# Moving an indirect scatter within GpSimd's step in a fused attention and mixture-of-experts kernel

## The chip, the cores and the metric

The kernel runs on one core of a Trainium2 chip. Five engines work side by side and meet only at semaphores: TensorE (PE, with its weight loads PEld), VectorE (DVE), ScalarE (ACT), GpSimd (POOL) and SyncE (SP, which here only issues DMAs). Each engine takes its instructions in the order in which they are written. The metric is the device time of one execution in microseconds (us). Three runs of the kernel before gave 5396.56 to 5398.93, median 5396.99 us.

## The reference

Eight images of 64x64 positions with 64 channels pass a batch norm, a depthwise 3x3 convolution and a linear layer; 128 text tokens are appended, which makes 4224 tokens a batch. Then, all in float32:

```
h = concatenate([tok(x), txt])                    # (8, 4224, 64)
h = h + attn(layernorm(h))    # one head, softmax(QK/8 + bias), bias = sum of beta*cos(2 pi |i-j| / T)
z = layernorm(h)
logits = z @ gate_w + gate_b ; top 2 of 16 experts, their softmax as weights
moe = sum over the two of  w * (relu(z @ w1 + b1) @ w2 + b2)
h = h + (layernorm(z + moe) * gamma + beta)
```

## The kernel before, in words

After the convolution stage (`tokenise`, to about 390 us) the function `attend` works in steps. A batch has 33 tiles of 128 tokens; three tiles make a chunk, 11 chunks a batch, so there are 88 steps `n`, in batches `b` of 11 (`c` counts the step within its batch). In each step every engine runs its own function `step(a)`, written by hand as one list of work on several chunks:

- The attention of chunk `n`. PE goes through 17 units of two tiles in nine pairs: it makes the scores, ACT takes their exponential (`exponential(n, u)`), PE weighs the values with them (`weigh`). Between these PE makes the products for the row maxima of chunk `n+1` (`tops`), which DVE reduces (`reduce`, L1661).
- The routing of chunk `n-1`. DVE takes its mean (`token_mean`), POOL centres and squares it (`token_stats`, L987 and L991), DVE sums the squares behind its fifth reduction (`token_variance`, L1719), POOL makes the normed tokens `z` (`token_norm`, L997 and L1003). PE turns `z` and makes the gate's logits, DVE finds the two best experts and, at the very end of the step, the rows in a DRAM buffer where each token goes (`own_rows`; the row numbers are written into `z` at L1766). ACT rounds `z` into the tile `z_rows` (`token_high`, L1196), behind the exponential of unit 10; POOL writes the low half of `z_rows` (`token_low`, L1009).
- The scatter of chunk `n-2`. POOL issues six indirect DMAs (`scatter`, L1020), one for each of three tiles and two experts, which write the rows of `z_rows` into DRAM. There is one tile `z_rows`. So ACT's `token_high(n-1)` waits until the rows of chunk `n-2` have landed (semaphore `scattered`), and so does `own_rows(n-1)`.
- The experts of the batch before, three "trios" of tiles in each step from `c = 2` on, in batches from 1 on: PE turns the tiles (L1437), ACT rounds them (`round_tiles`, `halves`, L1205), PE makes the hidden layer (`hidden_layer`, L1445 and L1446), ACT the relu, PE the output layer (L1453), DVE adds the bias (`add_bias`, `y_slot`, L1797). The second trio's `round_tiles` stands on ACT behind `token_high` and the exponential of unit 11.
- In batches from 2 on (`back`) the result of a chunk two batches earlier: POOL fetches its rows with six indirect DMAs (`pick`, L1031), DVE weighs and adds them (`combine`, L1817), POOL finishes the layer norm (`output_stats`, `output_norm`).
- Up to batch 6 (`prep`) the keys and values of the next batch: POOL centres, squares and scales a chunk (`centre`, `square`, `scale`), copies it to the values (`copy_values`, L940), PE turns it (L1303).

POOL's list in a step of the kernel before is: copy of the next query's extra rows (`next_extra_rows`, L949; it waits for DVE's `shift_row` at the end of the step before), `token_stats`, centre and square, `token_norm`, copies of the next query (`extra_rows`, `high_rows`), `pick`, rstd and scale, `copy_values`, `scatter(n-2)`, `output_stats`, `token_low`, `output_norm`. In batch 0 the scatter starts with step 2; there are 86 steps with one, and two more scatters behind the last step. The batches have no experts in steps `c = 0` and `1`, and batches 0 and 1 no `pick`; batch 7 prepares no keys. SP's list (weights, tiles, tables, results) and the order of ACT, PE and DVE do not change.

Of the kernel before, what the change touches and what calls it, by code (L numbers as in the profile page):

```python
# [56 lines left out]
TRIOS = 27  # L57
# [5 lines left out]
FILLS = 16 * -(-PARITY // SLOTS)  # L63
# [48 lines left out]
def stand_alone(eng, passed):  # L112


    eng.sem_inc(passed, 1)
# [380 lines left out]
def attend(nc, d, weights, residual, mean, rstd, eye, scratch, out):  # L496
# [8 lines left out]
    with ExitStack() as ctx:  # L505
# [3 lines left out]
        def sem(name):  # L509
            return ctx.enter_context(nc.semaphore(name))  # L510
# [111 lines left out]
        S = {n: sem(n) for n in names}  # L622
# [78 lines left out]
        CHUNK_ROWS = 16 * 2 * CHUNK_TILES  # L701
# [213 lines left out]
        def _(pool):  # L915
# [3 lines left out]
            def centre(j, c):  # L919

                nc.gpsimd.tensor_tensor(centred[:], residual[:, ds(j * CHUNK_TILES, CHUNK_TILES), :],
                                        whole(mean[:, ds(c * CHUNK_TILES, CHUNK_TILES)]),
                                        ALU.subtract).then_inc(S["x_centred"], 1)
                pool.wait_ge(S["x_centred"], j + 1)

            def square():

                nc.gpsimd.tensor_tensor(squared[:], centred[:], centred[:], ALU.mult).then_inc(S["m_sq"], 1)

            def scale(j, c, slot=0, before=1):  # L930
                pool.wait_ge(S["t_ready"], j + 3 - before)
                stand_alone(pool, S["pool_passed"])
                nc.gpsimd.tensor_tensor(normed[:, slot], centred[:], whole(rstd[:, ds(c * CHUNK_TILES, CHUNK_TILES)]),
                                        ALU.mult).then_inc(S["x_ready"], 1)
                pool.wait_ge(S["x_ready"], j + 2)

            def copy_values(j, p, c):

                stand_alone(pool, S["pool_passed"])
                nc.gpsimd.tensor_copy(values[:, p, ds(c * CHUNK_TILES, CHUNK_TILES), 0:CH - 1],  # L940
                                      normed[:, 0, :, 0:CH - 1]).then_inc(S["v_ready"], 1)

            def next_extra_rows(r, prepared):

                pool.wait_ge(S["wave_in"], 16 * r + 16)
                pool.wait_ge(S["v_ready"], prepared + 2)
                pool.wait_ge(S["row_used"], r + 1)
                stand_alone(pool, S["pool_passed"])
                nc.gpsimd.tensor_copy(next_q[E0:E1, :], waves[E0:E1, :]).then_inc(S["ext_ready"], 1)  # L949
                pool.wait_ge(S["ext_ready"], 2 * r + 1)  # L950

            def extra_rows(r):

                nc.gpsimd.tensor_copy(query1[E0:E1, ds((r % 2) * CHUNK, CHUNK)],
                                      waves[E0:E1, :]).then_inc(S["ext_ready"], 1)

            def high_rows(r):
                pool.wait_ge(S["ext_ready"], 2 * r + 2)
                pool.wait_ge(S["g_high"], r + 1)
                stand_alone(pool, S["pool_passed"])  # L960
                for to in (query1, query2):
                    nc.gpsimd.tensor_copy(to[0:CH, ds((r % 2) * CHUNK, CHUNK)],
                                          next_q[0:CH, :]).then_inc(S["q_copied"], 1)
# [20 lines left out]
            def token_stats(r):  # L984
                pool.wait_ge(S["r_dve"], r * R_OPS + 2)
                stand_alone(pool, S["pool_passed"])
                nc.gpsimd.tensor_tensor(r_cent[:], residual[:, ds(r * CHUNK_TILES, CHUNK_TILES), :], whole(r_mean[:]),  # L987
                                        ALU.subtract).then_inc(S["r_centred"], 1)
                pool.wait_ge(S["r_centred"], r + 1)
                stand_alone(pool, S["pool_passed"])  # L990
                nc.gpsimd.tensor_tensor(r_sq[:], r_cent[:], r_cent[:], ALU.mult).then_inc(S["r_squared"], 1)  # L991
                pool.wait_ge(S["r_squared"], r + 1)

            def token_norm(r):
                pool.wait_ge(S["r_dve"], r * R_OPS + R_STATS)
                stand_alone(pool, S["pool_passed"])
                nc.gpsimd.tensor_tensor(r_rstd[:], r_var[:], half[:], ALU.pow).then_inc(S["r_rooted"], 1)  # L997
                pool.wait_ge(S["r_rooted"], r + 1)
                pool.wait_ge(S["z_turned"], r + 1)
                pool.wait_ge(S["z_high"], r + 1)  # L1000
                pool.wait_ge(S["z_kept"], 16 * r + 16)
                stand_alone(pool, S["pool_passed"])
                nc.gpsimd.tensor_tensor(z[:, :, 0:CH], r_cent[:], whole(r_rstd[:]), ALU.mult).then_inc(S["z_ready"], 1)  # L1003
                pool.wait_ge(S["z_ready"], r + 1)
# [9 lines left out]
            def scatter(r):  # L1014
                pool.wait_ge(S["r_dve"], r * R_OPS + R_ROWS)
                stand_alone(pool, S["pool_passed"])
                for t in range(CHUNK_TILES):
                    for k in range(2):
                        at = z[:, t, CH + 2 + k:CH + 3 + k].bitcast(U32)
                        nc.gpsimd.indirect_dma_start(scratch.rows, bass.IndirectOffsetOnAxis(ap=at, axis=0),  # L1020
                                                     z_rows[:, t, :], None).then_inc(S["scattered"], 16)

            def pick(m, b, p):
                pool.wait_ge(S["found"], m * FOUND + FOUND)
                pool.wait_ge(S["y_dve"], m * Y_OPS + 1)
                pool.wait_ge(S["y_kept"], (b + 1) * TRIOS * 16 + 16)
                stand_alone(pool, S["pool_passed"])
                for t in range(CHUNK_TILES):
                    for k in range(2):
                        at = row_at[:, 2 * t + k:2 * t + k + 1]  # L1030
                        nc.gpsimd.indirect_dma_start(picked[:, t, k, :], None, scratch.outputs[p],  # L1031
                                                     bass.IndirectOffsetOnAxis(ap=at, axis=0)).then_inc(S["picked_in"], 16)
# [28 lines left out]
            def step(a):  # L1061
                n = a.n
                if a.nxt:
                    next_extra_rows(n + 1, n + CHUNKS if a.prep else STEPS)
                if a.route:
                    token_stats(n - 1)
                if a.prep:
                    pool.wait_ge(S["m_mean"], n + 1)
                    stand_alone(pool, S["pool_passed"])
                    centre(n + CHUNKS, a.c)  # L1070
                    square()
                    pool.wait_ge(S["m_sq"], n + 1)
                if a.route:
                    token_norm(n - 1)
                if a.nxt:
                    pool.wait_ge(S["pv_done"], n * UNITS + UNITS)
                    stand_alone(pool, S["pool_passed"])
                    extra_rows(n + 1)
                    high_rows(n + 1)
                if a.back:  # L1080
                    pick(a.read_back, a.b - 2, a.p)
                if a.prep:
                    pool.wait_ge(S["q_copied"], 2 * n + 4)
                    pool.wait_ge(S["m_var"], n + 1)
                    stand_alone(pool, S["pool_passed"])
                    nc.gpsimd.tensor_tensor(rstd[:, ds(a.c * CHUNK_TILES, CHUNK_TILES)], variance[:], half[:],
                                            ALU.pow).then_inc(S["m_pow"], 1)
                    pool.wait_ge(S["m_pow"], n + 1)
                    scale(n + CHUNKS, a.c)
                    copy_values(n + CHUNKS, 1 - a.p, a.c)  # L1090
                if a.scatter:
                    if isinstance(a.b, int) and a.b == 1 and isinstance(a.c, int) and a.c == 1:
                        pool.wait_ge(scratch.filled, FILLS)
                    if a.back and isinstance(a.c, int) and a.c == 1:
                        pool.wait_ge(S["turn_mm"], (a.b - 1) * TRIOS + 1)
                    scatter(n - 2)
                if a.back:
                    output_stats(a.read_back)
                if a.route:
                    token_low(n - 1)  # L1100
                if a.back:
                    output_norm(a.read_back)

            steps(pool, step)
            scatter(STEPS - 2)
            token_stats(STEPS - 1)
# [884 lines left out]
```

## Time and profile before

| | |
|---|---|
| median of three runs | 5396.99 us |
| the profiled execution | 5395.98 us, span 5393.5 us |
| PE busy | 3922.6 us (73%), mean granted clock 0.843 |
| PEld busy | 2716.0 us (50%) |
| DVE busy | 2734.9 us (51%) |
| POOL busy | 1997.1 us (37%) |
| ACT busy | 1654.9 us (31%) |
| L1020, six scatters a step | 528 instructions, 518.1 us |
| L1196 `z_rows` on ACT | 88 instructions, 31.8 us busy, 926.4 us idle before them |

Idle time in a group's line is the time for which its engine stood still just before it, with what ended the wait. Idle time of an engine costs something only when another engine, in the end PE here, waits for it; so the waits are read engine by engine and followed to PE. The granted clock is a share of 2.4 GHz: 1.00 is 2.4, 0.50 is 1.2 GHz. A stretch is given as start and end in us from the span's start.

### The profile page before, as it was taken

How to read it: one execution, taken by the hardware profiler on the slowest of the kernel's cores; microseconds unless marked ns; L12 is line 12 of the kernel's file. 1: busy time of each engine (PE TensorE's matmuls, PEld its weight loads, DVE VectorE, ACT ScalarE, POOL GpSimd, SP SyncE). 2: the span in 40 equal slices, each digit the busy share in tenths (PEclk: the TensorE clock that was granted, in tenths of full speed). 3: DMA queues.
4: the chain of work that ended last, by engine and by line, in shares of the span. 5: the costliest groups of instructions: out<-in, count | busy, mean ns of one | idle time of the engine just before them, and what ended most of it. 6: DMA issues, size and time to landing. Idle time of an engine off the chain costs nothing. (4 is left out here: it accounts for less than half of the span.)

```text
span 5393.5 us, 86721 instructions
## 1 busy us (share of the span) xinstructions
PE 3922.6 (73%) x20271; PEld 2716.0 (50%) x20271; DVE 2734.9 (51%) x7238; ACT 1654.9 (31%) x2688; POOL 1997.1 (37%) x2744
## 2 busy tenths in 40 slices
PE   3219888888878787877778777787878878888651
PEld 2205555565545554555545555555545555555451
DVE  8715555544545455544555545454554545454355
ACT  1013333333333332333323333333323333333200
POOL 1112223222344344443344434444343444443444
PEclk6659999899988888988888888888888888898755
DMA  9560000122112221222212221222212221222262
GB/s 328 163 215 7 12 12 13 49 64 63 48 44 64 62 66 29 63 65 64 54 37 66 64 64 35 57 68 61 62 34 66 64 62 39 62 69 67 67 168 64
DMA packets 495742, 372.21 MB, mean 69 GB/s; under 512 B 190622, under 2 KB 469718, under 8 KB 494806
## 3 DMA queue, kind: packets, MB, share of 16 engines
q1 hardware_dynamic: 440426, 222.27, 15.3%
q10 hardware_dynamic: 21344, 95.95, 5.0%
q0 software_dynamic: 33792, 51.97, 3.7%
q8 instruction: 66, 1.08, 0.1%
q14 instruction: 114, 0.93, 0.1%
HBM read 254.08 MB, written 156.85 MB: 76 GB/s over the span
## 5 line engine op out<-in xcount | busy, mean ns | idle before, releaser
L1661 DVE TENSOR_REDUCE maxima<-tops 128x1 f32<-128x512 f32 x2112 | 1390.0, 686 | 1603.3 <-PE tops L1320 1577.4
L1150 ACT ACTIVATE probs<-scores 128x768 f32<-128x768 f32 (+1 forms) x1496 | 1162.1, 791 | 1460.6 <-PE scores L1361 1440.6
L1359 PE MATMUL scores<-query,keys 100*128 (+1 forms) x2904 | 1063.1, 366 | 188.2 <-ACT probs L1150 187.5
L1372 PE MATMUL turned<-probs,values 128*64 128x384 f32 x5808 | 1174.4, 512 | 0.0
L1320 PE MATMUL tops<-keys,next_q 100*128 100x512 f32 (+1 forms) x2376 | 1032.3, 448 | 90.0 <-DVE maxima L1661 72.9
L1361 PE MATMUL scores<-query,keys 128*128 (+1 forms) x2904 | 1032.9, 356 | 0.0
L1359 PEld LDWEIGHTS scores<-query,keys 100*128 100x128 f32 x2904 | 593.5, 204 | 284.7 <-ACT probs L1150 247.1
L1445 PE MATMUL turned<-halves,w_slot 128*128 128x128 f32 x567 | 171.3, 325 | 669.2 <-ACT halves L1205 669.2
L1320 PEld LDWEIGHTS tops<-keys,next_q 100*128 100x128 f32 x2376 | 478.0, 207 | 356.4 <-DVE maxima L1661 233.7
L1361 PEld LDWEIGHTS scores<-query,keys 128*128 128x128 f32 x2904 | 588.9, 203 | 77.5
L1020 POOL DMA_INDIRECT token_rows<-z_rows,z x528 | 518.1, 981 | 191.4 <-issue 176.5
L1372 PEld LDWEIGHTS turned<-probs,values 128*64 128x64 f32 x5808 | 367.6, 139 | 417.5 <-issue 352.1
L1445 PEld LDWEIGHTS turned<-halves,w_slot 128*128 128x128 f32 x567 | 132.1, 233 | 747.4 <-issue 747.4
L1031 POOL DMA_INDIRECT picked<-expert_rows,row_at x396 | 383.3, 968 | 114.4 <-issue 113.5
L1037 POOL TENSOR_TENSOR y_cent<-y,y_mean 128x192 f32<-128x192 f32 x66 | 33.1, 501 | 838.4 <-DVE y_mean L1824 838.4
L1196 ACT ACTIVATE z_rows<-z 128x189 fp32r<-128x189 f32 x88 | 31.8, 361 | 926.4 <-DMA token_rows<-z_rows,z 926.4
L987 POOL TENSOR_TENSOR r_cent<-residual,r_mean 128x192 f32<-128x192 f32 x88 | 44.5, 506 | 498.9 <-DVE r_mean L1714 498.9
L997 POOL TENSOR_TENSOR r_rstd<-r_var,half_x 128x3 f32<-128x3 f32 x88 | 76.3, 867 | 326.4 <-DVE r_var L1720 326.4
L1453 PEld LDWEIGHTS turned<-w_slot,hidden 128*128 128x128 f32 x1134 | 167.2, 209 | 44.3 <-issue 37.7
L1122 POOL DMA_INDIRECT values<-expert_rows,values x132 | 126.3, 957 | 143.8 <-DVE values L1920 50.9
L949 POOL CAST next_q<-waves 36x384 fp32r<-36x384 f32 x88 | 44.2, 502 | 349.5 <-DVE query L1675 298.5
L1446 PE MATMUL turned<-halves,w_slot 128*128 128x128 f32 x567 | 169.4, 322 | 0.0
(203 smaller groups left out, 4352.6 us busy)
## 6 DMA issues: line engine op xcount, KB each, us to landing
w_slot<-expert_pack SPq DMA_DIRECT2D x567, 128.0 KB, 2.1
token_rows<-zero ACTq DMA_DIRECT2D x1, 38976.0 KB, 117.0
token_rows<-token_rows ACTq DMA_DIRECT2D x7, 5184.0 KB, 66.7
z_slot<-token_rows SPq DMA_DIRECT2D x567, 64.0 KB, 1.8
w_slot<-expert_pack SPq DMA_DIRECT2D x567, 64.0 KB
expert_rows<-y_slot SPq DMA_DIRECT2D x189, 96.0 KB
keys<-expert_pack ACTq DMA_DIRECT2D x81, 192.0 KB, 3.1
kept_tokens<-z SPq DMA_DIRECT2D x88, 102.0 KB, 2.4
```

The lines of the kernel that those rows point to most:

```text
L1020: nc.gpsimd.indirect_dma_start(scratch.rows, bass.IndirectOffsetOnAxis(ap=at, axis=0), z_rows[:, t, :], None).then_inc(S["scattered"], 16)
L1031: nc.gpsimd.indirect_dma_start(picked[:, t, k, :], None, scratch.outputs[p], bass.IndirectOffsetOnAxis(ap=at, axis=0)).then_inc(S["picked_ ...
L1122: nc.gpsimd.indirect_dma_start(last_picked[k][:, i // 2, i % 2, :], None, scratch.outputs[p], bass.IndirectOffsetOnAxis(ap=last_at[k][:, i ...
L1150: nc.scalar.activation(probs[:, prob_slot(u), 0:k, :], scores[score_slot(u)][:, 0:k, 0:CHUNK], ACT.Exp).then_inc(S["p_done"], 1)
L1320: mm = nc.tensor.matmul(tops[k % 2][:, to:to + n], next_q[0:E1, t * P:(t + 1) * P], keys1[0:E1, p * SEQ + a:p * SEQ + a + n], start=True, ...
L1359: nc.tensor.matmul(scores[score_slot(u)][:, i, 0:CHUNK], keys1[0:E1, cols], query1[0:E1, at], start=True, stop=False)
L1361: mm = nc.tensor.matmul(scores[score_slot(u)][:, i, 0:CHUNK], keys2[:, cols], query2[:, at], start=False, stop=True)
L1372: mm = nc.tensor.matmul(acc[i * CH:(i + 1) * CH, 0:CHUNK], values[:, p, t, :], probs[:, prob_slot(u), i, :], start=(u == 0), stop=(t >= TI ...
L1445: nc.tensor.matmul(misc[:, at], w_slot[:, j, 0:HIDDEN], halves[:, at], start=True, stop=False)
L1446: mm = nc.tensor.matmul(misc[:, at], w_slot[:, j, HIDDEN:2 * HIDDEN], halves[:, at], start=False, stop=True)
L1453: mm = nc.tensor.matmul(misc[:, j * CH:(j + 1) * CH], hidden[:, j * P:(j + 1) * P], w_slot[:, j, 2 * HIDDEN:2 * HIDDEN + CH].bitcast(F32), ...
L1661: ins = nc.vector.tensor_reduce(maxima[:, t, j:j + 1], tops[k % 2][:, :], AX.X, ALU.max)
```

## The change

In POOL's `step` the block that ends in `scatter(n - 2)`, with its two guards for the first use of the buffer, moves from behind `copy_values` to the place behind `next_extra_rows`, ahead of `token_stats`. In steps with a next chunk and a scatter a wait for `scattered` is added ahead of `extra_rows`: POOL goes on to the query's copies only when the six scatters of this step have landed. Nothing else changes.

```diff
                 if a.nxt:
                     next_extra_rows(n + 1, n + CHUNKS if a.prep else STEPS)
+                if a.scatter:
+                    if isinstance(a.b, int) and a.b == 1 and isinstance(a.c, int) and a.c == 1:
+                        pool.wait_ge(scratch.filled, FILLS)
+                    if a.back and isinstance(a.c, int) and a.c == 1:
+                        pool.wait_ge(S["turn_mm"], (a.b - 1) * TRIOS + 1)
+                    scatter(n - 2)
                 if a.route:
                     token_stats(n - 1)
...
                 if a.nxt:
                     pool.wait_ge(S["pv_done"], n * UNITS + UNITS)
+                    if a.scatter:
+                        pool.wait_ge(S["scattered"], (n - 1) * CHUNK_ROWS)
                     stand_alone(pool, S["pool_passed"])
                     extra_rows(n + 1)
...
                     copy_values(n + CHUNKS, 1 - a.p, a.c)
-                if a.scatter:
-                    if isinstance(a.b, int) and a.b == 1 and isinstance(a.c, int) and a.c == 1:
-                        pool.wait_ge(scratch.filled, FILLS)
-                    if a.back and isinstance(a.c, int) and a.c == 1:
-                        pool.wait_ge(S["turn_mm"], (a.b - 1) * TRIOS + 1)
-                    scatter(n - 2)
                 if a.back:
                     output_stats(a.read_back)
```

## Rows read from the trace of the kernel before

**Rows 1.** Waits, whole span: engine, line, waited for, us in total, times, longest

```profile
ACT z_rows L1196 <- DMA token_rows<-z_rows,z: 926.4, 86, 12.3
```

**Rows 2.** Waits of PE in four stretches: 482:925, 925:1449, 1449:4517, 4517:5090

```profile
PE scores L1359 <- ACT probs L1150: 62.2, 10, 6.6
...
PE turned L1445 <- ACT halves L1205: 72.5, 9, 10.5
...
PE turned L1445 <- ACT halves L1205: 515.9, 45, 11.8
PE scores L1359 <- ACT probs L1150: 103.7, 10, 10.7
...
PE turned L1445 <- ACT halves L1205: 80.8, 10, 9.0
PE scores L1359 <- ACT probs L1150: 15.5, 2, 7.8
```

**Rows 3.** Timeline of ACT, one middle step: start, length, instruction, idle before

```profile
2529.69 0.81 ACT L1150 ACTIVATE probs<-scores 128x768 f32<-128x768 f32 x1 [1.02 <-PE scores L1361]
2542.40 0.36 ACT L1196 ACTIVATE z_rows<-z 128x189 fp32r<-128x189 f32 x1 [11.89 <-DMA token_rows<-z_rows,z]
```

**Rows 4.** Timeline of PE, the same step

```profile
2530.99 1.51 PE L1372 MATMUL turned<-probs,values 128*64 128x384 f32 x8
2543.98 0.44 PE L1445 MATMUL turned<-halves,w_slot 128*128 128x128 f32 x1 [11.48 <-ACT halves L1205]
...
2551.31 0.52 PE L1303 MATMUL turned<-eye,normed 128*64 128x128 f32 x3
```

**Rows 5.** Stretches of it: length, busy time by engine, PEclk, DMA share, GB/s

```profile
2508.20:2531.00 22.80, 22.25 (x124) 15.32 (x123) 16.30 (x41) 9.33 (x15) 11.25 (x17) 1.00 0.27 68
...
2544.00:2548.60 4.60, 4.60 (x16) 4.33 (x17) 2.44 (x7) 1.24 (x2) 0.00 (x0) 0.51 0.28 86
```

**Rows 6.** Timeline of POOL, the same step

```profile
2508.21 0.51 POOL L949 CAST next_q<-waves 36x384 fp32r<-36x384 f32 x1 [0.85 <-POOL result L1056]
2513.09 0.51 POOL L987 TENSOR_TENSOR r_cent<-residual,r_mean 128x192 f32<-128x192 f32 x1 [4.38 <-DVE r_mean L1714]
...
2529.94 0.95 POOL L1031 DMA_INDIRECT picked<-expert_rows,row_at  x1 [0.30 <-issue]
...
2533.70 1.09 POOL L1020 DMA_INDIRECT token_rows<-z_rows,z  x1 [0.58 <-issue]
...
2540.16 0.95 POOL L1020 DMA_INDIRECT token_rows<-z_rows,z  x1 [0.31 <-issue]
```

**Rows 7.** The scatters of all steps: ns min/median/max; issue to landing

```profile
L1020 POOL DMA_INDIRECT token_rows<-z_rows,z x528: 954/959/1326, 507.5 to 5111.6; - x176
...
DMA to landing us min/median/max: 2.2/2.2/4.3
```

**Rows 8.** Timeline of DVE, the same middle step

```profile
2508.21 0.16 DVE L1766 CAST z<-place 128x6 uint32<-128x6 f32 x1 [0.22 <-DVE place L1762]
...
2518.89 0.34 DVE L1719 TENSOR_REDUCE r_squares<-r_sq 128x3 f32<-128x192 f32 x1
...
2546.06 0.69 DVE L1661 TENSOR_REDUCE maxima<-tops 128x1 f32<-128x512 f32 x1 [13.52 <-PE tops L1320]
...
2547.88 0.55 DVE L1817 TENSOR_TENSOR picked<-picked,z_back 128x384 f32<-128x384 f32 x1
...
2550.14 0.35 DVE L1797 TENSOR_TENSOR y_slot<-turned,w_slot 128x192 f32<-128x192 f32 x1
```

**Rows 9.** Timeline of ACT, batch 0: step 1 has no scatter, step 2 one

```profile
470.76 0.35 ACT L1196 ACTIVATE z_rows<-z 128x189 fp32r<-128x189 f32 x1
...
507.10 0.81 ACT L1150 ACTIVATE probs<-scores 128x768 f32<-128x768 f32 x1 [1.02 <-PE scores L1361]
```

**Rows 10.** Timeline of POOL: the copies that begin step 2 and step 11

```profile
482.81 0.50 POOL L949 CAST next_q<-waves 36x384 fp32r<-36x384 f32 x1 [10.93 <-DVE query L1675]
...
890.64 0.50 POOL L949 CAST next_q<-waves 36x384 fp32r<-36x384 f32 x1 [12.02 <-DVE query L1675]
```

## The prediction, as it stood before the result was known

> **What bounds the kernel now.** I read the list of waits first. Its third-longest entry is one semaphore: ACT stands still 926.4 us in 86 steps, each time ahead of `z_rows`, until the scatter of two chunks ago has landed [rows 1]. Idle time on ACT matters only if PE waits behind it, so the waits of PE come next, stretch by stretch. In all 86 steps PE then waits for ACT: in steps with experts for the second trio's `halves`, which stand on ACT behind `z_rows` and one exponential, in the others for an exponential. These waits sum to 62.2 + 72.5 + 515.9 + 103.7 + 80.8 + 15.5 us [rows 2] and some 6 us of one more step without experts, in batch 1, put down like the ten of 62.2: 857 us. The timelines of a middle step show it whole. ACT begins the exponential of unit 10 at 2529.69 and then idles 11.89 us [rows 3]. PE ends its weighing at 2530.99 + 1.51 = 2532.50 and idles 11.48 us [rows 4]. POOL, meanwhile, issues the six scatters from 2533.70 to 2541.11 [rows 6], though their row numbers had been written at 2508.21 [rows 8]: POOL's order alone makes them late. Outside that hole PE is full: 22.25 of 22.80 us busy at granted clock 1.00. After the hole it does 4.6 us at 0.51, the 1.2 GHz level, before the clock is back [rows 5]. So PE bounds the steps, the scatter's place makes a hole in each, and each hole costs a second time in slow clock.
>
> **What the move does to POOL.** The copy that begins the step ends at 2508.72, the row numbers are there at 2508.37. With the 0.58 us ahead of the first scatter and the 7.41 us of the six [rows 6] the scatter now runs from 2509.3 to 2516.7. Its last issue, at 2515.8, lands 2.2 us later, at worst 4.3 [rows 7]: 2518.0, at worst 2520.1. ACT asks for that at 2530.4, so its wait goes with over 10 us to spare.
>
> Behind the scatter, `token_stats` starts at 2516.7 and not at 2513.09; centring and squaring take 0.51 us each with some 0.4 us of gaps, end 2518.1. DVE fetches the squares at 2518.89 [rows 8]: 0.8 us of slack, on which the cost of the move rests. If the six took the longest time seen of one, 1.33 for 0.96 us, they would end 2.2 us later and DVE, and PE behind its row maxima, would wait 1.4 us a step; with POOL starting sooner than I think the cost is nothing, and no gain hides there, since DVE takes the squares only behind its fifth reduction. In batches 0 and 1 the row numbers come behind the copy that begins the step, and the slack there is near nothing. I take 0.1 us over all steps, nearest to the row's own times: 86 x 0.1 = 9 us.
>
> The added wait for `scattered` stands behind `token_norm`. The squares' sum ends at 2519.23 and two POOL operations follow, so POOL comes there after the usual landing, and after the worst one too: nothing. If it were not so, the query's copies, `pick` and the scaling would queue behind it. `pick` follows under 0.7 us later than now: its last issue at 2530.6 lands by 2532.8 if it takes as long as a scatter, and DVE multiplies the picked rows 1.82 us after its first reduction of that stretch (2547.88 against 2546.06, rows 8), in the new step about 2535.4: 2.6 us of slack. The scaled chunk for PE's turn (L1303) is there by 2533.5, PE wants it after 2538. SP's list is not moved; its one wait for all of a batch's rows, in step `c = 1`, ends earlier. The 86 x 6 DMAs are the same, moved from beside an idle DVE to beside a busy one.
>
> On that last point the rows say: the last `pick`, issued while DVE reduces, took 0.95 us, the last scatter, with DVE idle, 0.95 too [rows 6]. The Trainium skill says otherwise for such DMAs (SBUF — State Buffer, "SBUF: two separate sides"): GpSimd writes their descriptors through a port pair which a VectorE operation in a two-port mode holds alone; it gives 620 ns alone against some 3100 ns beside one. By that the six would be, as an estimate from that page, 15 us longer and the change a loss; by the row, nothing.
>
> **What the wait's end gives, step by step.** Steps with experts in batches 2 to 6 (45): with no wait ACT starts `z_rows` 0.7 us after the exponential of unit 10, at 2530.4. In the old trace the hidden layer started 2543.98 - 2542.40 = 1.58 us behind `z_rows`; now that would be 2532.0, before PE ends its weighing at 2532.50. So the whole idle time goes, 515.9 / 45 = 11.46 us. From there to the turn at 2551.31 PE took 7.33 us. Next late is DVE: PE needs the bias sum (L1797), and DVE works without a gap from its first reduction, 2546.06, to the end of that sum, 2550.49, which is 4.43 us and stays. The 2.08 us ahead of this reduction ran at 0.51 and take 1.05 at full clock; with 0.1 us for the semaphore the stretch is 5.58 us, and 1.75 us go. If PE did all its work of this stretch at full clock and DVE held nothing up, it would be 4.6 x 0.49 = 2.25 us; if the clock stayed low, 0. Sum: 45 x (11.46 + 1.75) = 594 us.
>
> Batch 0 shows the new step already: step 1 has no scatter, and ACT does not idle ahead of `z_rows` [rows 9]. From that `z_rows` to the next step's copy are 482.81 - 470.76 = 12.05 us [rows 9, 10]. Step 2, up to its exponential of unit 10, took 507.10 - 482.81 = 24.29. With 0.7 between them a step with a timely scatter takes 37.05 us; steps 2 to 10 took (890.64 - 482.81) / 9 = 45.31. Each saves 8.26 us, 2.05 more than PE's idle time (6.2). For these nine and step 11, which has no experts either, 10 x 8.26 = 83 us.
>
> With those two extras the rest: steps without experts in batches 2 to 6, 103.7 + 10 x 2.05 = 124; batch 1, 72.5 + 9 x 1.75 = 88 and one step without experts 8.1; batch 7, 80.8 + 9 x 1.75 = 96.5 (one of its ten waits is in the tail and short) and 15.5 + 2 x 2.05 = 19.6. All: 594 + 83 + 124 + 88 + 8 + 96.5 + 19.5 = 1013 us, less 9 = 1004. The profiled execution took 5395.98 us, 2.5 over its span and 1.0 under the median: 5396 - 1004 = 4392, and I say **4390 us**. Head and tail, about 890 us, do not change.
>
> **Rivals.** *The statistics come late* (chance 0.09): DMAs at their longest in the new place, 1.4 us more in each of 86 steps, 120 us: 4510. For: the slack is 0.8 us or less. Against: all medians lie within 5 ns of the shortest [rows 7].
>
> *Only the hole closes* (0.06): what the slow clock gives back is lost to DVE's chain and to small waits in the new, tighter step: 5396 - 857 = 4539 us. For: DVE becomes the limit in that stretch. Against: step 1 of batch 0, where both came back.
>
> *Nothing happens* (0.02): another wait holds `z_rows` at the same place, 5396. ACT's only other wait there is for `z`, made 9 us earlier; hardly possible, unless the landing were over 10 us late.
>
> *Slower* (0.03): in its new place the scatter is held up by DVE's operations on SBUF, and everything behind it on POOL is late. The average step gains 1013 / 86 = 11.8 us; the scatter may grow by the slack, 0.8 us, for nothing, and from 12.6 us more, 2.1 us for each of the six, the step loses: DVE then waits for the squares where ACT waited for the rows. At 3.5 us a scatter (2.5 more) a step loses 14.2 - 11.8 = 2.4 us: 5396 + 86 x 2.4 = 5600 us. This is what the skill's page above would make of it. Against: the `pick` beside a busy DVE.
>
> **Numbers.** The forecast has 0.80, with a range of its own of 4320 to 4460: from all the slow clock coming back (0.5 to 1 us more a step, 70 us) to the bound of 0.9 us lost a step. The range of 8 in 10 takes in most of the two middle rivals on the upper side: 4310 to 4540. Under 0.2% (11 us) can't be told from no change here. Faster by more: 0.80 + 0.09 + 0.06 = 0.95; within: 0.02; slower: 0.03.
>
> **What would show it.** Right: ACT's wait for the scatter is gone from the list, or nearly; PE's waits for `halves` and exponentials shrink from 857 us to under 60; PE's share rises to about 85% and its mean clock above 0.9; a middle step with experts takes 42 to 43 us, one of batch 0 about 37; POOL issues the six within a microsecond of the copy (L949), in the same 0.96 us each; DVE's idle time ahead of L1719 stays under 20 us. Wrong: six scatters longer than 8 us, DVE waiting long for `r_sq`, or a new wait of ACT or PE for `z`, the picked rows or the scaled chunk; or a granted clock that stays low though the hole is gone.

## The result and the profile after

The changed kernel takes 4364.1 us (median of four runs, 4362.24 to 4365.02), the kernel before beside it 5397.09 (5396.56 to 5398.93): ratio 0.8085, interval 0.8071 to 0.8099. 4390 was predicted. The lines of `step` and below stand two to eight lines lower in the new file (DVE's maxima are L1663, the squares' sum L1721, `halves` L1207, PE's hidden layer L1447, its turn L1305).

From the page of the changed kernel, the busy times and the granted clock in 40 slices:

```profile
span 4360.5 us, 86809 instructions
...
PE 3730.2 (86%) x20271; PEld 2540.4 (58%) x20271; DVE 2708.8 (62%) x7238; ACT 1648.3 (38%) x2688; POOL 1995.8 (46%) x2744
...
PEclk7656999999999999999999999999999999999655
```

PE has lost 192 us of busy time with the same work (3922.6 before), because nearly all of it now runs at the upper clock (mean 0.922, 0.843 before). The other 841 us of 1033 were idle time. The list of waits no longer has the line of ACT and the scatter [rows 1]. What PE still waits for over the whole span (engine, line, waited for, us, times, longest), first the largest sum in the steps, then all that is left for `halves` and the exponentials:

```profile
PE tops L1322 <- DVE maxima L1663: 88.5, 234, 2.5
```

```profile
PE turned L1447 <- ACT halves L1207: 0.3, 1, 0.3
```

Where [rows 2] had 857 us of waiting for ACT, 0.3 us is left in the whole span. The timeline of a middle step with experts, from 1573.72 to 1616.26 (42.54 us, 55.78 or 56.81 before), shows why. POOL, to be read beside [rows 6]:

```profile
1573.72 0.50 POOL L949 CAST next_q<-waves 36x384 fp32r<-36x384 f32 x1 [0.92 <-POOL result L1056]
1575.20 1.09 POOL L1020 DMA_INDIRECT token_rows<-z_rows,z  x1 [0.98 <-DVE z L1772]
...
1581.66 0.96 POOL L1020 DMA_INDIRECT token_rows<-z_rows,z  x1 [0.31 <-issue]
1582.69 0.50 POOL L987 TENSOR_TENSOR r_cent<-residual,r_mean 128x192 f32<-128x192 f32 x1
1583.37 0.51 POOL L991 TENSOR_TENSOR r_sq<-r_cent 128x192 f32<-128x192 f32 x1 [0.18 <-POOL r_cent L987]
```

The six run 1.5 to 8.9 us behind the copy's start instead of 25.5 to 32.9, and the squares come straight behind them. ACT, to be read beside [rows 3]:

```profile
1595.06 0.81 ACT L1152 ACTIVATE probs<-scores 128x768 f32<-128x768 f32 x1 [1.02 <-PE scores L1363]
1595.76 0.35 ACT L1198 ACTIVATE z_rows<-z 128x189 fp32r<-128x189 f32 x1
...
1596.70 0.49 ACT L1207 ACTIVATE halves<-turned 128x384 fp32r<-128x384 f32 x1
```

`z_rows` has no idle time ahead of it; it had 11.89 us. PE beside [rows 4], and the whole step by engine (length, busy time of PE, PEld, DVE, ACT, POOL, clock, DMA share, GB/s) beside [rows 5]:

```profile
1596.36 1.51 PE L1374 MATMUL turned<-probs,values 128*64 128x384 f32 x8
1597.80 0.33 PE L1447 MATMUL turned<-halves,w_slot 128*128 128x128 f32 x1
...
1603.58 0.49 PE L1305 MATMUL turned<-eye,normed 128*64 128x128 f32 x3
```

```profile
1573.70:1616.26 42.56, 41.53 (x236) 28.46 (x235) 27.60 (x78) 18.82 (x32) 23.54 (x34) 1.00 0.31 85
```

The first matmul on `halves` follows the weighing at once and takes 0.33 us, not 0.44 behind 11.48 us of idle time. PE is busy 41.53 of 42.56 us at clock 1.00.

Two groups answer to the two risks. The scatters of all steps [rows 7], and the sum of the squares on DVE with DVE's idle time ahead of it:

```profile
L1020 POOL DMA_INDIRECT token_rows<-z_rows,z x528: 954/958/1237, 483.3 to 4081.0; - x176
```

```profile
L1721 DVE TENSOR_REDUCE r_squares<-r_sq x88: 341/344/354, 455.0 to 4063.9; 128x3 f32<-128x192 f32 x88
...
  POOL r_sq L991: 21.2, 16
```

Beside a busy DVE the scatters keep their median of 958 ns (959 before). DVE waits 21.2 us for the squares, of which two waits, at 4031 and 4063 behind the last full steps, make 11.9: 9.3 us lie in the steps. In the kernel before it is 6.7 us, in one wait behind the last step, and nothing in the steps.

### The profile page after: what moved, and what is told of

Its sections match the earlier page's. It is cut to its first block and busy times, and to the rows that moved or that the text cites. A ratio compares the mean times of both kernels' runs of the same rounds, so it can differ in the third digit from the quotient of the medians.

```text
span 4360.5 us, 86809 instructions
## 1 busy us (share of the span) xinstructions
PE 3730.2 (86%) x20271; PEld 2540.4 (58%) x20271; DVE 2708.8 (62%) x7238; ACT 1648.3 (38%) x2688; POOL 1995.8 (46%) x2744
## 5 line engine op out<-in xcount | busy, mean ns | idle before, releaser
L1663 DVE TENSOR_REDUCE maxima<-tops 128x1 f32<-128x512 f32 x2112 | 1385.1, 686 | 614.1 <-PE tops L1322 587.7
L1322 PE MATMUL tops<-keys,next_q 100*128 100x512 f32 (+1 forms) x2376 | 980.6, 426 | 107.5 <-DVE maxima L1663 88.5
L1361 PE MATMUL scores<-query,keys 100*128 (+1 forms) x2904 | 1009.1, 348 | 0.7 <-issue 0.7
L1363 PE MATMUL scores<-query,keys 128*128 (+1 forms) x2904 | 984.5, 339 | 0.0
L1020 POOL DMA_INDIRECT token_rows<-z_rows,z x528 | 518.3, 982 | 319.0 <-DVE z L1772 169.3
L1361 PEld LDWEIGHTS scores<-query,keys 100*128 100x128 f32 x2904 | 554.2, 191 | 89.7 <-ACT probs L1152 52.0
L1363 PEld LDWEIGHTS scores<-query,keys 128*128 128x128 f32 x2904 | 550.9, 190 | 67.5
L949 POOL CAST next_q<-waves 36x384 fp32r<-36x384 f32 x88 | 44.2, 503 | 337.7 <-DVE query L1677 284.9
L322 PE MATMUL ps_l<-lin_both,conv 128*128 128x128 f32 x256 | 45.2, 353 | 147.5 <-DVE residual L385 145.8
L1212 ACT ACTIVATE hidden<-turned 128x384 f32<-128x384 f32 x189 | 92.8, 491 | 207.0 <-PE turned L1448 199.2
L373 DVE SCALAR_TENSOR_TENSOR conv<-padded,taps,conv 128x1024 f32<-128x1024 f32 x128 | 162.8, 1346 | 0.0
L1799 DVE TENSOR_TENSOR y_slot<-turned,w_slot 128x192 f32<-128x192 f32 x189 | 67.0, 355 | 146.7 <-PE turned L1455 145.0
L1455 PE MATMUL turned<-w_slot,hidden 128*128 128x64 f32 x1134 | 154.1, 272 | 0.0
L1447 PEld LDWEIGHTS turned<-halves,w_slot 128*128 128x128 f32 x567 | 108.0, 191 | 76.0 <-issue 76.0
```

The source lines that it names most:

```text
L373: ins = nc.vector.scalar_tensor_tensor(out=acc, in0=window, scalar=taps[:, k:k + 1], in1=acc, op0=ALU.mult, op1=ALU.add)
L1322: mm = nc.tensor.matmul(tops[k % 2][:, to:to + n], next_q[0:E1, t * P:(t + 1) * P], keys1[0:E1, p * SEQ + a:p * SEQ + a + n], start=True, ...
L1361: nc.tensor.matmul(scores[score_slot(u)][:, i, 0:CHUNK], keys1[0:E1, cols], query1[0:E1, at], start=True, stop=False)
L1363: mm = nc.tensor.matmul(scores[score_slot(u)][:, i, 0:CHUNK], keys2[:, cols], query2[:, at], start=False, stop=True)
L1447: nc.tensor.matmul(misc[:, at], w_slot[:, j, 0:HIDDEN], halves[:, at], start=True, stop=False)
L1455: mm = nc.tensor.matmul(misc[:, j * CH:(j + 1) * CH], hidden[:, j * P:(j + 1) * P], w_slot[:, j, 2 * HIDDEN:2 * HIDDEN + CH].bitcast(F32), ...
```

## The experiments

The theory: PE's hole of some 11 us and the slow clock behind it come from one wait, of ACT for a scatter that POOL's order makes late; the slow clock is a cost of its own; and the new place costs only as much as it delays the squares that DVE wants. The ratios stand against the kernel before, on the same chip.

**late_round.** If only ACT's place of waiting matters, the hole must go with POOL left as it was. In the kernel before, ACT makes `z_rows` later:

```diff
-                    if u == 10 and a.route:
-                        token_high(n - 1)
...
                     if u == 15 and a.ffn:
                         round_tiles(a.trio + 2)
+                    if u == 15 and a.route:
+                        token_high(n - 1)
```

> The kernel before, POOL's order as it was (scatter behind the values' copy); only ACT's rounding of z into z_rows (token_high) moves in ACT's order, from behind the exponential of unit 10 to behind that of unit 15 and the third trio's rounding. Theory (ACT asked for the landed rows too early for POOL's order, and PE stood behind ACT): without the hole the scatter lands some 34 us into a step of 42.5 and ACT now asks at about 36, so ACT no longer waits, PE's waits of 857 us go, and the time is that of the changed kernel, 4340 to 4375 us. Rival (POOL gains by having the scatter early: shorter scatters, an earlier table in step c = 1, a better packed POOL): POOL is as before, so the time stays near 5397, or falls by less than a third of the 1033 us.

Measured: 4381.52 us, ratio 0.8109 (0.8087 to 0.8132), clock 0.921. The scatter is as late as ever and the time falls by 1014 us all the same, so it was never the transfer but what stood on ACT behind the wait. It missed its range by 6.5 us. Its waits (those of POOL and PE over the whole span, that of SP's sequencer from 1780 to 1840):

```profile
POOL z_rows L1009 <- ACT z_rows L1196: 242.5, 88, 11.2
POOL next_q L949 <- DMA waves<-in_waves_q: 43.1, 7, 9.7
```

```profile
SPq L115 <- DMA token_rows<-z_rows,z: 25.3, 1, 25.3
```

```profile
PE tops L1320 <- ACT next_q L1143: 23.2, 8, 4.3
```

POOL's low half of `z_rows` now waits for ACT, but a middle step takes 42.68 us for the 42.54 of the changed kernel, so little comes of that. Most is lost once a batch. SP goes on in step `c = 1` only when all rows of the batch before have landed; it waits 25.3 us for them, 0.6 us in the changed kernel, and so loads the waves for the next query's copy (L949) late. That copy waits 5.9 us and PE, behind ACT, 4.0 us. The first step with experts of batch 3 takes 48.5 us between ACT's copies of the sums (L1155), 43.4 in the changed kernel, and the other batches from 2 to 6 show the same. It is the one place where the trace shows the late scatter itself still costing PE time.

**filled_hole and filled_full.** They keep the wait and take only the slow clock away: in the kernel before PE makes products in the hole, which nobody reads, 20 to 32 a step in the first and 30 to 45 in the second (the number goes by batch):

```diff
+                    if a.nxt:
+                        pe.wait_ge(S["top_used"], (n + 1) * MAXES + 16)
+                        for _ in range(FILL[a.b if isinstance(a.b, int) else 2]):
+                            nc.tensor.matmul(tops[1][:, 0:BANK], next_q[0:E1, 0:P],
+                                             keys1[0:E1, a.nxt[0] * SEQ:a.nxt[0] * SEQ + BANK], start=True, stop=True)
                     hidden_layer(f + 1)
```

> The kernel before with PE's hole left open in time but filled: ahead of the second trio's hidden layer PE runs 20 (batch 1), 32 (batches 2 to 6) or 24 (batch 7) products whose result nobody reads, about 6 to 10 us of work, less than the hole of 7.7, 11.5 and 8.9 us. ACT waits for the rows as before. It runs in the steps with experts, 62 of 86. Theory (the hole costs twice, the second time because PE runs at 1.2 GHz for some 5 us behind it): with the clock at 1.00 behind the hole a step loses 1.75 to 2.8 us, 110 to 160 us in all: 5235 to 5290 us, and the mean granted clock rises well over 0.843. Rival (only the idle time counted; behind the hole DVE sets the pace whatever the clock): 5385 to 5400 us though the clock rises.

> The kernel before with PE's hole filled nearly to its end: 30 (batch 1), 45 (batches 2 to 6) or 35 (batch 7) products that nobody reads, at the 0.236 us each that the 32 of the first filling took: 7.1, 10.6 and 8.3 us in holes of 7.7, 11.5 and 8.9. ACT waits for the rows as before. In the first filling 4 us of the hole were left and the matmuls behind it still took 0.41 us, so it did not part the two theories. Theory (the hole costs twice): with under 1 us left the matmuls behind it take 0.28 us, a step with experts loses 1.75 to 2.8 us, 62 steps 110 to 160 us: 5235 to 5290 us. Rival (behind the hole DVE sets the pace whatever the clock): the matmuls are short but the time stays within 15 us of the kernel before.

Measured: 5389.54 us, ratio 0.9986 (0.9968 to 1.0005), and 5264.74 us, ratio 0.9752 (0.9735 to 0.9769). PE around the end of the hole, first `filled_hole`, then `filled_full`:

```profile
2524.84 7.55 PE L1511 MATMUL tops<-keys,next_q 100*128 100x512 f32 x32
2536.40 0.44 PE L1445 MATMUL turned<-halves,w_slot 128*128 128x128 f32 x1 [4.01 <-ACT halves L1205]
2536.64 0.42 PE L1446 MATMUL turned<-halves,w_slot 128*128 128x128 f32 x1
```

```profile
2427.97 10.49 PE L1511 MATMUL tops<-keys,next_q 100*128 100x512 f32 x45
2439.53 0.30 PE L1445 MATMUL turned<-halves,w_slot 128*128 128x128 f32 x1 [1.07 <-ACT halves L1205]
2439.67 0.27 PE L1446 MATMUL turned<-halves,w_slot 128*128 128x128 f32 x1
```

The first test failed as a test: 4.0 us of idle time were left, the matmuls behind them still took 0.42 us, and the granted clock of the 4.6 us behind the hole was 0.51 as before. In the second the hole is 1.07 us, they take 0.27 at a granted clock of 1.00, and 132 us go while ACT's wait stays (925.9 us in 86 steps). So the slow clock is a cost of its own: over its 62 filled steps 2.1 us each, where I had priced 1.75.

**mid_place.** The prediction said that POOL's order alone makes the scatter late. Here it stands half way, behind the query's copies and ahead of `pick`:

```diff
                     high_rows(n + 1)
+                if a.scatter:
+                    ...
+                    scatter(n - 2)
                 if a.back:
                     pick(...)
...
-                    scatter(n - 2)
```

> The scatter goes half as far up: behind the next query's copies and ahead of pick. Theory (what counts is when the rows land against ACT's asking 22 us into the step, and the picked rows against DVE's asking some 27 us into it): the six run from about 16 to 23 us, land at 24.5, so ACT waits 2 to 3 us and PE 1 to 2; pick is 7.4 us later than in the changed kernel, lands at 32 and DVE waits some 3 us for the picked rows in the 66 steps that have a pick. Steps with pick 46 to 48.5 us (42.55 in the changed kernel), steps of batch 0 about 38: 4600 to 4760 us. Rival (any place ahead of the values' copy will do): 4364.

Measured: 4762.42 us, ratio 0.8808 (0.8773 to 0.8842), 2 us above the range. Half the way gives 633 of 1033 us. Its waits:

```profile
DVE picked L1817 <- DMA picked<-expert_rows,row_at: 244.2, 66, 7.6
ACT z_rows L1196 <- DMA token_rows<-z_rows,z: 163.7, 86, 4.5
...
PE turned L1303 <- DVE y_slot L1797: 120.3, 45, 3.6
```

There is still a wait for the scatter, and a second one for `pick`, which the six now push back. With the scatter first in the step the one is gone, and of the other a single wait of 6.5 us is left in the whole span.

**spent_small.** The rival "the statistics come late", made on purpose: in the changed kernel one more POOL operation, whose result nobody reads, stands between scatter and squares in 86 steps.

```diff
                     scatter(n - 2)
+                    nc.gpsimd.tensor_tensor(spent[:, 4:7], spent[:, 0:3], half[:], ALU.pow)
                 if a.route:
                     token_stats(n - 1)
```

> The changed kernel with one POOL operation more behind the scatter in each of its 86 steps (a power of 3 columns into a tile nobody reads, about 0.89 us as the other powers take), so token_stats comes 0.9 us later. Theory (after the move the squares reach DVE just in time, 0.36 us early in a middle step): DVE waits 0.5 to 0.6 us in a middle step, a little more in the first steps of a batch, PE behind it: 4364 + 40 to 65 = 4405 to 4430 us. Rival (DVE's wait for the squares has more cover, since DVE idles 1.4 us a little later in the step): under 10 us more, up to 4374.

Measured: 4442.13 us, ratio 0.8233 (0.8206 to 0.8261), 12 us above the range: 78 us more, 0.91 us a step on average for an operation of 0.888 us. DVE's idle time ahead of the squares rises from 21.2 to 65.5 us, PE's waits for DVE's maxima as follows:

```profile
PE tops L1326 <- DVE maxima L1667: 135.3, 231, 3.0
```

So the slack behind the scatter is all but used up, and this operation costs its whole length on average: 0.79 us in a middle step, 0.85 in most steps of batch 0, though only 0.3 in one of batch 1. As an estimate at this rate, which no run checks, six scatters longer by 0.3 us each would have cost some 140 us (6 x 0.3 x 86 x 0.91).

The waits do not make up the 78 us: DVE's grew by 44, PE's by 47. Some 15 us of the rest are in DVE's scaling behind the sum (`r_var`, L1722, here L1726). A step of batch 0 of the changed kernel shows it beside POOL, and below stands the line for all its steps (ns min/median/max):

```profile
641.61 0.52 DVE L1722 TENSOR_SCALAR r_var<-r_squares 128x3 f32<-128x3 f32 x1
641.59 0.51 POOL L921 TENSOR_TENSOR centred_x<-residual,mean 128x192 f32 x1 [0.40 <-POOL r_sq L991]
```

```profile
L1722 DVE TENSOR_SCALAR r_var<-r_squares x88: 168/170/520, 455.3 to 4064.3; 128x3 f32<-128x3 f32 x88
```

It takes 170 ns in the kernel before, never over 172. In the changed kernel 36 of 88 are longer, up to 520 ns; each of them began while POOL centred or squared a chunk and ended 22 to 26 ns behind POOL's operation. All 36 together are 7.0 us too long, in `spent_small` 70 of them 22.0 us. Squares that come just in time cost DVE this too, and the list of waits does not show it.

**spent_later and squares_later.** If it is only the squares' due time that counts, DVE taking them two reductions later covers the operation. The first is `spent_small` with this edit, the second the changed kernel with it:

```diff
-                    if k == 4 and a.route:
+                    if k == 6 and a.route:
                         token_variance(n - 1)
```

> The changed kernel with the one extra POOL operation of 0.89 us behind the scatter, which alone made it 4442 us, and with DVE taking the squares two reductions later (behind the seventh, not the fifth). Theory (that extra operation cost 78 us only because the squares come to DVE with less than 0.9 us to spare): two reductions are 1.3 us of cover, DVE no longer waits for the squares, and the time goes back to 4350 to 4385. Rival (POOL's whole chain is on the path: z, pick and the scaled chunk all 0.9 us later): 4420 to 4450.

> The changed kernel with DVE taking the squares two reductions later, nothing else. Theory: DVE's 21 us of waiting for the squares go, z comes 1.3 us later but still 2 us ahead of PE: 5 to 20 us less than the changed kernel beside it. Rival (the waits are at ends of batches, where DVE has other work to wait for): no difference over 5 us.

Measured: 4317.43 us, ratio 0.8000 (0.7983 to 0.8017), and 4306.32 us, ratio 0.7977 (0.7965 to 0.7989); the changed kernel on the same chip (**after_again**) 4363.14, ratio 0.8090 (0.8070 to 0.8109).

> The changed kernel itself, beside the others on the same chip: 4364 us, within 0.3%.

The cover works, but both fell too far, 33 and some 37 us below their ranges: `squares_later` is 57 us below the changed kernel, and the steps had only 9.3 us of waiting for squares and 7.0 us of longer scaling to give. The theory lacked something. PE in the same stretch of a middle step, the changed kernel and then `squares_later`, and DVE in the changed kernel:

```profile
1583.15 0.45 PE L1322 MATMUL tops<-keys,next_q 100*128 100x512 f32 x1
...
1585.46 1.09 PE L1322 MATMUL tops<-keys,next_q 100*128 100x512 f32 x2
1586.39 0.78 PE L1455 MATMUL turned<-w_slot,hidden 128*128 128x64 f32 x6
1587.10 1.51 PE L1374 MATMUL turned<-probs,values 128*64 128x384 f32 x8
```

```profile
1562.02 0.45 PE L1322 MATMUL tops<-keys,next_q 100*128 100x512 f32 x1
...
1564.30 0.74 PE L1322 MATMUL tops<-keys,next_q 100*128 100x512 f32 x2
1564.88 0.78 PE L1455 MATMUL turned<-w_slot,hidden 128*128 128x64 f32 x6
1565.58 1.51 PE L1374 MATMUL turned<-probs,values 128*64 128x384 f32 x8
```

```profile
1583.63 0.69 DVE L1663 TENSOR_REDUCE maxima<-tops 128x1 f32<-128x512 f32 x1 [1.02 <-PE tops L1322]
1584.24 0.34 DVE L1721 TENSOR_REDUCE r_squares<-r_sq 128x3 f32<-128x192 f32 x1
1584.62 0.20 DVE L1722 TENSOR_SCALAR r_var<-r_squares 128x3 f32<-128x3 f32 x1
1584.73 2.56 DVE L1663 TENSOR_REDUCE maxima<-tops 128x1 f32<-128x512 f32 x4
```

Here PE makes five `tops` close together, and each needs the tile that DVE's reduction of an earlier one frees. The sum of the squares and its scaling stand between two of these reductions, 1584.24 to 1584.73 in the changed kernel, so PE's last two products are held back: 1.09 us for 0.74, and from the first product to the weighing 3.95 us for 3.56. That 0.39 us is all of the step's gain (42.54 to 42.20, within the reading). Behind the seventh reduction PE has all its products of the stretch out.

**squares_fifth and before_later.** Two runs to tell place and lateness apart: the changed kernel with the sum one reduction later (`k == 5`), and the kernel before with it two later (`k == 6`).

> The changed kernel with token_variance behind the sixth reduction. Theory (place among the products): half a way at most, since this one still stands between two reductions that PE waits for: 4320 to 4360 us. Rival (lateness alone): one reduction, 0.69 us, is more cover than the 0.2 to 0.5 us by which the squares are late, so nearly all of the 57 us are there already: 4305 to 4318 us.

> The kernel before with one edit: DVE sums the squares (token_variance) behind its seventh reduction, not its fifth. Theory (the 57 us that the same edit saved in the changed kernel come from the sum's place among PE's five row-maxima products of that stretch, whatever the scatter does): the same is gained in each step here too, 0.4 to 0.7 us in 86 steps, so 5335 to 5365 us, ratio 0.989 to 0.994. Rival (the gain is only that POOL's late squares no longer hold DVE up, which they do 6.7 us in all in the kernel before): 5385 to 5400 us, ratio above 0.998.

Measured: `squares_fifth` 4349.14 us, ratio 0.8061 (0.8034 to 0.8089). The interval overlaps the changed kernel's, so the 14 us are not sure by the times alone. The traces bear them out: from the copy that begins step 2 to the end `squares_fifth` takes 3870 us, the changed kernel 3883 and 3882 in its two traces. (The profiled execution of `squares_fifth` lost 15 us ahead of the steps, so its span is no shorter.) A middle step stays at 42.56, one of batch 0 falls from 37.25 to 36.75. One reduction of cover removes most of the lateness: DVE's idle time ahead of the squares falls to 13.8 us, 11.4 of them the two waits at the end, and the scaling is 2.9 us too long in all and not 7.0, which makes 11 us together. The place among the products still costs its 0.4 us. So of the 57 us some 12 are lateness and some 45 place.

`before_later` went against both: 5502.07 us, ratio 1.0188 (1.0160 to 1.0216), slower by 103 us. I had forgotten my own first finding. Its POOL, the same wait on POOL in the kernel before, and its waits:

```profile
2545.59 0.50 POOL L949 CAST next_q<-waves 36x384 fp32r<-36x384 f32 x1 [0.85 <-POOL result L1056]
...
2558.27 0.86 POOL L997 TENSOR_TENSOR r_rstd<-r_var,half_x 128x3 f32<-128x3 f32 x1 [5.12 <-DVE r_var L1720]
...
2572.35 1.09 POOL L1020 DMA_INDIRECT token_rows<-z_rows,z  x1 [0.58 <-issue]
```

```profile
2519.62 0.86 POOL L997 TENSOR_TENSOR r_rstd<-r_var,half_x 128x3 f32<-128x3 f32 x1 [3.84 <-DVE r_var L1720]
```

```profile
ACT z_rows L1196 <- DMA token_rows<-z_rows,z: 1034.6, 86, 14.0
```

In the old order POOL waits for the squares' sum (5.12 us for 3.84) ahead of everything up to the scatter; its first issue comes 26.76 us behind the copy instead of 25.49 [rows 6], and ACT's wait grows by 108 us [rows 1], which is about the 103 us lost. Batch 0 shows the edit without this cost: there POOL waits for another sum ahead of the scatter (the kernel before),

```profile
685.86 0.86 POOL L1086 TENSOR_TENSOR rstd<-variance_x,half_x 128x3 f32 x1 [3.24 <-DVE variance_x L1642]
```

so a later square delays no scatter, and each such step of `before_later` takes 44.4 us where they took 44.6 to 46.1, 45.3 in the mean. The edit gave as much there in the changed kernel (37.25 to 36.36), but in part by the lateness, which the kernel before does not have, so the two 0.9 us need not have one cause. The edit that gains 57 us in the new order costs 103 in the old one: it shows from the other side what the move cut, the tie between the scatter and all that stands ahead of it.

## Why the prediction was right

**The wait.** It went whole, and the hole with it, as forecast: a middle step took 42.54 us (42 to 43 foretold), one of batch 0 37.25 (37.05), and PE's turn came 29.86 us behind the copy instead of 43.10 [rows 4, 6], 13.24 us earlier, where 11.46 + 1.75 = 13.21 had been summed. `late_round` shows that the hole was ACT's order of waiting, `mid_place` that the lateness was POOL's order, `filled_full` that the clock was a second cost.

**The sum, by stage.** The span fell by 1033 us, of which 4.7 are in the stage ahead of the steps and not the change's. Batch 0: 71 (74 foretold); batch 1: 100 (104); batches 2 to 6: 732 (718); batch 7 and the tail: 124 (116). The time is 26 us below the forecast, mostly from the slow clock, priced at 1.75 us from one step: that term was too small. Every second middle step took 56.81 us before, and in it the slow stretch was longer. The kernel before, first the 0.9 us behind the 4.6 of [rows 5], then a stretch 5.3 to 6.3 us behind the hole of the next step:

```profile
2548.60:2549.50 0.90, 0.90 (x8) 0.86 (x7) 0.78 (x2) 0.35 (x2) 0.00 (x0) 1.00 0.00 0
...
2605.10:2606.10 1.00, 1.00 (x6) 0.90 (x5) 0.72 (x2) 0.76 (x1) 0.00 (x0) 0.50 0.00 0
```

In the one the clock is back, in the other it is still at its lower level. All these steps take 42.5 us now, so the mean step gave 13.75 us and not 13.2. I had read one step and not its neighbour.

**The lateness of the squares.** 0.1 us a step was taken, 9 us in all; 9.3 us of idle time are in the steps, and `squares_fifth` gives some 12 us back. Right in size, but by luck in part. The slack of 0.8 us, on which this cost was said to rest, was mis-sized: in the middle step shown POOL's squares end at 1583.88 and DVE takes them at 1584.24, 0.36 us later. The first scatter starts 0.98 us behind the copy, where 0.58 had been taken from its old place, and DVE comes 0.16 us sooner than reckoned. By the prediction's rule a delay of 0.89 us would have cost a middle step 0.1 us; `spent_small` cost it 0.79. The sign "under 20 us" of idle time was missed by a little, 21.2, for the two waits behind the last steps. And that no gain hides in the place of the sum was wrong: the sum stood in PE's way, for some 45 us.

**The rivals.** "Only the hole closes", 4539 us, fell with the clock of 1.00 in the steps, and "nothing happens" with ACT's list. "The statistics come late" is real as a mechanism, 0.91 us a step in `spent_small`, but the scatter did not lengthen. "Slower", by scatters held up beside a busy DVE, fell with L1020: mean 982 ns, 981 before, longest 1237 and not 1326. The Trainium skill (SBUF — State Buffer, "SBUF: two separate sides") had spoken for that rival; no scatter here shows its effect. What the traces show is the other way round and small, DVE's scaling held beside POOL's operations (7.0 us in all).

**The added wait** for `scattered` ahead of the query's copies shows no time in the trace of the changed kernel. A version without it was not tried, so that it costs nothing rests on the trace alone.

## What to carry to other kernels

Look for the transfer whose inputs are ready long before the engine's list reaches it: its place in the list, not its length, may set the step. Then look at what stands behind each wait on the waiting engine; moving the waiting instruction back (`late_round`) gave nearly as much as moving the transfer forward. When the hole is closed, go through the order again, since an edit that costs in the old order (the later sum, +103 us) can gain in the new one (-57 us): the best version here is the changed kernel with the sum behind the seventh reduction, 4306 us.

## What the hardware showed

Behind 4.0 us of idle time PE's 128x128 matmuls on `halves` took 0.41 to 0.44 us, at a granted clock of 0.51 (2536.40 to 2541.00 of `filled_hole`), and behind 1.07 us 0.27 to 0.30, at 1.00 (2439.53 to 2444.00 of `filled_full`): with 7.6 us of products in the hole nothing measurable came back (ratio 0.9986, filled_hole), with 10.5 us 2.5% (filled_full). A POOL power of 128x3 elements took 888 ns, longer than the 0.51 us of a 128x192 product. And a scaling of 128x3 elements on DVE that took 170 ns alone took up to 520 beside a POOL operation of 0.51 us, and ended some 25 ns behind it.
